# Path stage of a graph-network kernel: four of ten tiles' messages are summed by TensorE in PSUM

## What was changed

The messages of tiles 0 to 5 of each group are added by VectorE as before; for tiles 6 to 9 TensorE multiplies the product by the identity and accumulates in four PSUM banks at the path's segment. The ring of products has six buffers in place of four. The banks are opened and closed by zero matmuls, and ScalarE copies them into the message tiles. The same-row sums of the group before are issued on TensorE behind every fourth path. W is transposed ahead of the first group, into other banks, and a copy of it is kept. In the last group ScalarE's copies stand between its carries.

```diff
# GpSimd: clear only the tiles that VectorE adds to
-                pool.memset(msg[g % 2][:, 0:SIZES[g] * D], 0.0).then_inc(S["group_zeroed"], 1)
+                pool.memset(msg[g % 2][:, 0:VT * D], 0.0).then_inc(S["group_zeroed"], 1)
...
# TensorE
+            def tile_sum(t):
+                at = (t - t // GT * GT) * D
+                if t % GT >= VT:
+                    pe.wait_ge(S["big_out"], PT * (t // GT) + t % GT - VT + 1)
+                sum_tile(t, t, [msg[t // GT % 2][:, at + h * H:at + h * H + H] for h in range(2)], t // 4)
...
+            def open_or_close(first):
+                for b in range(4):
+                    mm = pe.matmul(p_big[:, b * D:(b + 1) * D], zero_l, zero_r, start=first, stop=not first)
+                return mm
+
+            pe.wait_ge(S["w_loaded"], 16)
+            pe.wait_ge(S["cols_ready"], 4)
+            for k in range(KD):
+                for c in range(KD):
+                    mm = pe.transpose(p_w[k][:, c * P:(c + 1) * P], wload[:, c, k * P:(k + 1) * P], ident[:])
+                mm.then_inc(S["wt_psum"], 1)
+            pe.wait_ge(S["path_ready"], 1)
+            words = [pe.alloc_register(f"peword{w}") for w in range(NPATH // 2)]
+            pe.load(words, path_w)
             for g in range(NG):
-                if g == 1:
-                    (the same wait and transposes of W)
-                for t in range(STARTS[g], ENDS[g]):
-                    at = (t - STARTS[g]) * D
-                    sum_tile(t, t, [msg[g % 2][:, at + h * H:at + h * H + H] for h in range(2)], t // 4)
+                if g:
+                    pe.wait_ge(S["big_out"], PT * g)
+                open_or_close(True)
+                for n in range(NPATH):
...
+                    pe.wait_ge(S["path_step"], 2 * NPATH * g + max(2 * n, 1))
+                    pe.matmul(p_big[:, bass.ds(to, PT * EXT)], ident[:], prod[(NPATH * g + n) % RING][:, VT * EXT:GT * EXT],
+                              start=False, stop=False).then_inc(S["added"], 1)
+                    if g and n % 4 == 3 and n < 4 * GT + 8 and n > 8:
+                        if n == 11:
+                            pe.wait_ge(S["w_kept"], KD)
+                        tile_sum((g - 1) * GT + (n - 8) // 4)
+                if g == NG - 1:
+                    tile_sum(STARTS[g])
+                open_or_close(False).then_inc(S["big_closed"], 1)
+            for t in range(STARTS[-1] + 1, ET):
+                tile_sum(t)
...
# ScalarE
+                if g < NG - 1:
+                    act.wait_ge(S["big_closed"], g + 1)
+                for c in range(PT if g < NG - 1 else 0):
+                    act.copy(msg[g % 2][:, (VT + c) * D:(VT + c + 1) * D].rearrange("p (r s) -> p r s", s=EXT),
+                             p_big[:].rearrange("p (r t s) -> p r t s", t=PT, s=EXT)[:, :, c, :]).then_inc(S["big_out"], 1)
                 act.wait_ge(S["path_done"], ENDS[g])
                 for t in range(STARTS[g], ENDS[g]):
                     at = (t - STARTS[g]) * D
+                    c = t - STARTS[g] - 1
+                    if g == NG - 1 and 0 <= c < PT:
+                        act.wait_ge(S["big_closed"], NG)
+                        (the same copy of tile c)
                     if t:
                         carry(t, t, 0, [msg[g % 2][0:1, at + h * H:at + h * H + H] for h in range(2)])
...
# VectorE
                 def product(n):
+                    if n % 2 == 0 and NPATH * g + n >= RING:
+                        dve.wait_ge(S["added"], NPATH * g + n - RING + 2)
...
-                    to = part(msg[k], to_seg[n], size)
+                    to = part(msg[k], to_seg[n], VT)
                     dve.wait_ge(S["path_step"], GROUP_STEPS * g + (2 * n + 1))
-                    dve.tensor_tensor(to, to, prod[n % 4].rearrange("p (t s) -> p t s", s=EXT)[:, 0:size, :], ALU.add
+                    dve.tensor_tensor(to, to, prod[(NPATH * g + n) % RING].rearrange("p (t s) -> p t s", s=EXT)[:, 0:VT, :], ALU.add
                                       ).then_inc(S["path_step"], 1)
```

More of the change, by code:

```diff
@@ L103, in build @@
         msg_tiles = arena[:, 4 * GW:6 * GW]
+        RING = 6
+        PT = 4
+        VT = GT - PT
         w_at = 6 * GW + 16
         prod_at = w_at + KD * D
-        prod = [arena[:, prod_at + k * GT * EXT:prod_at + (k + 1) * GT * EXT] for k in range(4)]
-        coef_at = prod_at + 4 * GT * EXT
+        prod = [arena[:, prod_at + k * GT * EXT:prod_at + (k + 1) * GT * EXT] for k in range(RING)]
+        coef_at = prod_at + RING * GT * EXT
         coef = arena[:, coef_at:coef_at + NPATH]
@@ L119, in build @@
         dst_b = arena[:, dst_at:dst_at + QB]
-        apart = arena[:, dst_at + QB + 1:dst_at + QB + 1 + BATCH * P]
-        assert dst_at + QB + 1 + BATCH * P <= NT * D
+        assert dst_at + QB <= NT * D
+        w_kept = arena[:, w_at:w_at + KD * D].rearrange("p (k q) -> p k q", k=KD)
         wload = arena[:, w_at:w_at + KD * D].rearrange("p (c i) -> p c i", c=KD)
@@ L142, in build @@
         assert 4 * KD * D + 4 * KD * P <= 2 * ET * P
+        apart = xT[:].rearrange("p k c q -> p (k c q)")[:, 0:BATCH * P]
         ident = sb("ident", [P, P], F32)
@@ L188, in build @@
         p_z = [bank("p_z0"), bank("p_z1")]
-        p_sum = [bank("p_sum0"), bank("p_sum1")]
-        p_misc = bank("p_misc")
-        p_tab = bank("p_tab")
+        p_big = es.enter_context(nc.psum_tensor("p_big", [P, 4 * D], F32))
+        p_sum = [p_big[:, 0:D], p_big[:, D:2 * D]]
+        p_misc = p_big[:, 2 * D:3 * D]
+        p_tab = p_big[:, 3 * D:4 * D]
         H = D // 2
@@ L199, in build @@
         p_out = p_t + p_z + p_sum
-        p_w = [p_misc, p_tab] + p_sum
+        p_w = p_t + p_z
         gamma_c, beta_c = (p_sum[0][:, k * KD:(k + 1) * KD] for k in (2, 3))
@@ L214, in build @@
             "carry0", "rank_step", "row_numbers", "rows_ready", "cols_psum", "same16_step", "same16_ready",
-            "acc_zeroed", "negb_ready", "rows_v", "table_sent", "reloaded", "table_float", "away_ready", "table_clear", "summed", "first_edges", "rows_again", "first_src", "b_loaded", "src0_psum", "src0_ready",
+            "acc_zeroed", "negb_ready", "rows_v", "table_sent", "reloaded", "table_float", "away_ready", "table_clear", "w_kept", "added", "big_closed", "big_out", "summed", "first_edges", "rows_again", "first_src", "b_loaded", "src0_psum", "src0_ready",
         )}
@@ L572, in sum_tile @@
                 same_products(t, j, 0, rows)
-            for g in range(NG):
-                if g == 1:
[L576 to L581, removed]
-                for t in range(STARTS[g], ENDS[g]):
-                    at = (t - STARTS[g]) * D
-                    sum_tile(t, t, [msg[g % 2][:, at + h * H:at + h * H + H] for h in range(2)], t // 4)
+            def tile_sum(t):
[3 more added lines that the diff above has]
+                sum_tile(t, t, [msg[t // GT % 2][:, at + h * H:at + h * H + H] for h in range(2)], t // 4)
@@ new lines, in _ @@
+            zero_l = ident0[0:1, 0:P // 2].bitcast(BF16)
+            zero_r = ident0[0:1, 0:P].bitcast(BF16).unsqueeze(1).broadcast_to([1, 2, 2 * P])
+            def open_or_close(first):
[8 more added lines that the diff above has]
+                mm.then_inc(S["wt_psum"], 1)
@@ new lines, in _ @@
+            pe.wait_ge(S["path_ready"], 1)
+            words = [pe.alloc_register(f"peword{w}") for w in range(NPATH // 2)]
+            pe.load(words, path_w)
+            word = {}
+            for g in range(NG):
+                if g:
+                    pe.wait_ge(S["big_out"], PT * g)
+                open_or_close(True)
+                for n in range(NPATH):
+                    if n % 2 == 0:
+                        word[0] = pe.snap(words[n // 2], min_val=0, max_val=EXT * SEGS ** 6 - 1)
+                    to = pe.snap((word[0] >> (4 * (3 * (n % 2) + 2) - 2)) & ((SEGS - 1) * PT * EXT), min_val=0,
+                                 max_val=(SEGS - 1) * PT * EXT)
+                    pe.wait_ge(S["path_step"], 2 * NPATH * g + max(2 * n, 1))
[8 more added lines that the diff above has]
+                open_or_close(False).then_inc(S["big_closed"], 1)
@@ L585, in _ @@
+            for t in range(STARTS[-1] + 1, ET):
+                tile_sum(t)
             pe.wait_ge(S["table_float"], 1)
-            pe.wait_ge(S["W_lo_ready"], KD)
             pe.transpose(p_tab[:, 0:NT], tab_rows, ident[0:NT, 0:NT]).then_inc(S["table_sum"], 1)
@@ L702, in _ @@
             act.wait_ge(S["consts"], 6)
-            act.activation(msg[0].rearrange("p (a q) -> p a q", q=P), ones[:].unsqueeze(1).broadcast_to([P, GT * KD, P]),
+            act.activation(msg[0][:, 0:VT * D].rearrange("p (a q) -> p a q", q=P), ones[:].unsqueeze(1).broadcast_to([P, VT * KD, P]),
                            ACT.Copy, scale=0.0).then_inc(S["first_group_zeroed"], 1)
@@ L755, in _ @@
                 same_matrix(STARTS[g], STARTS[g], 0)
-                if g == 1:
+                if g == 0:
                     for k in range(KD):
@@ L759, in _ @@
```

(14 more changed lines are left out.)

## What the kernel has to compute

```python
# first layer, on edges: 64 paths
x1 = x[src].reshape(-1, 16, 32)
x2 = edge_attr.reshape(-1, 16, 32)
i1, i2, i3 = path_indices.T
contrib  = coeffs[None, :, None] * x1[:, i1, :] * x2[:, i2, :]
edge_out = zeros(E, 16, 32).at[:, i3, :].add(contrib)
x = layernorm(x + zeros(N, 512).at[dst].add(edge_out.reshape(E, 512)))
# second layer: sum of x[src] by dst, Linear(W, b), relu, batch norm
x = layernorm(x + layer2(x, src, dst, W, b, gamma, beta))
```

## Baseline

| what | us |
|---|---|
| median of 3 runs | 847.07 (847.05 to 848.42) |
| the profiled execution's own time | 843.7 |
| its span in the profile | 841.9 |
| busy DVE, PE, ACT | 717.2, 603.0, 443.0 |
| first product of the path stage starts | 24.0 |
| last product starts | 255.2 |
| the 16 transposes of W start | 111.6 to 114.9 |

### One profiled run, no edit

The page is one execution under the profiler, slowest core; times in us unless marked ns, Lnnn a source line. Parts: engine busy times, 40 slices in busy tenths (PEclk is TensorE's granted clock), DMA queues, the critical chain, the costliest instruction groups (busy, mean ns, idle before and its releaser), DMA issues.

```text
span 841.9 us, 14355 instructions
## 1 busy us (share of the span) xinstructions
PE 603.0 (72%) x2241; PEld 384.1 (46%) x2241; DVE 717.2 (85%) x1741; ACT 443.0 (53%) x977; POOL 368.7 (44%) x373
## 2 busy tenths in 40 slices
PE   0000632615407398999999999996799999999996
PEld 0000532504305276777777777774466543333332
DVE  2899999999992378999999999997678679889887
ACT  2310541423504456777777677775588525555555
POOL 6787786785202222222222222221456373454540
PEclk9999975866857699999999999999899999999998
DMA  7930862943704566777776777763799779999995
GB/s 253 366 121 7 280 215 52 295 154 78 237 1 138 173 211 227 241 251 243 252 245 231 242 247 242 243 243 138 231 281 291 249 221 311 307 310 310 310 314 201
DMA packets 96827, 188.64 MB, mean 224 GB/s; under 512 B 18042, under 2 KB 18248, under 8 KB 96398
## 3 DMA queue, kind: packets, MB, share of 16 engines
q1 hardware_dynamic: 59662, 112.15, 38.5%
q0 software_dynamic: 25856, 55.58, 22.5%
q10 hardware_dynamic: 11264, 20.49, 6.4%
HBM read 129.16 MB, written 83.78 MB: 253 GB/s over the span
## 4 chain that ended last, share of the span: by engine, by line
DVE 30%; issue 22%; PE 14%; DMA 13%; DVEq 12%; ACT 7%; POOL 1%; ACTq 1%; SPq 1%; POOLq 0%
DVE stat L1012 10%; DVEq L977 6%; DVE arena L977 5%; DVE acc L1070 4%; DMA ring<-sum,node_row 4%; ACT sq L805 4%; PE p_tab L631 3%; DMA ring<-in_x 3%; DVEq L985 3%; DVE arena L985 3%; DVE arena L1137 2%; PE p_z L561 2%; PE p_t L561 2%; DMA ring<-z_d,cols_i 2%; DMA sum<-ring 2%
## 5 line engine op out<-in xcount | busy, mean ns | idle before, releaser
L447 POOL DMA_INDIRECT ring<-sum,node_row x79 | 81.3, 1029 | 214.7 <-DMA ring<-in_x 198.0
L977 DVE SCALAR_TENSOR_TENSOR arena<-arena 128x320 f32 x256 | 139.4, 546 | 8.7 <-DMA arena<-in_x,src_i 4.2
L985 DVE TENSOR_TENSOR arena<-arena 128x320 f32 x256 | 123.4, 482 | 3.2 <-DVE arena L985 1.9
L613 PE MATMUL p_z<-W_lo,x_hi 128*128 128x512 f32 (+1 forms) x316 | 124.5, 394 | 0.0
L612 PE MATMUL p_z<-W_hi,x_hi 128*128 128x512 f32 (+1 forms) x316 | 124.5, 394 | 0.0
L447 POOL DMA_INDIRECT arena<-sum,node_row x79 | 78.9, 999 | 85.3 <-DVE arena L1137 54.4
L801 ACT ACTIVATE stdv<-mv,epsc 128x1 f32<-128x1 f32 (+1 forms) x158 | 46.5, 294 | 122.6 <-DVE mv L1016 122.5
L561 PE MATMUL p_t<-arena,same 128*128 128x256 f32 x80 | 25.5, 449 | 116.8 <-ACT arena L720 88.5
L609 PE MATMUL p_z<-W_hi,x_lo 128*128 128x512 f32 (+1 forms) x316 | 92.8, 416 | 17.9 <-DVE x_lo L1035 13.9
L561 PEld LDWEIGHTS p_t<-arena,same 128*128 128x128 f32 x80 | 17.4, 224 | 121.3 <-issue 89.6
L609 PEld LDWEIGHTS p_z<-W_hi,x_lo 128*128 128x128 f32 (+1 forms) x316 | 53.4, 188 | 40.6 <-issue 33.2
(11 more groups left out here) (181 smaller groups left out, 1319.6 us busy)
## 6 DMA issues: line engine op xcount, KB each, us to landing
ring<-in_x SPq DMA_DIRECT2D x78, 256.0 KB, 2.7
x_d<-ring SPq DMA_DIRECT2D x78, 256.0 KB, 2.6
z_d<-arena SPq DMA_DIRECT2D x78, 256.0 KB, 2.0
ring<-x_d SPq DMA_DIRECT2D x78, 256.0 KB, 4.8
sum<-ring SPq DMA_DIRECT2D x60, 256.0 KB, 4.2
out<-xT ACTq DMA_DIRECT2D x26, 256.0 KB, 4.7
out<-WT ACTq DMA_DIRECT2D x26, 256.0 KB, 4.7
out<-acc ACTq DMA_DIRECT2D x26, 256.0 KB, 4.6
```

The costliest lines, as they stand in the source:

```text
L447: pool.indirect_dma_start(dest, None, table, bass.IndirectOffsetOnAxis(index[0:rows, at:at + 1], 0), **bounds).then_inc(done, 16)
L613: mm = pe.matmul(p_z[k][0:rows, :], x1_hi[:, k, c, 0:rows], W_lo[:, c, :], start=False, stop=(c == KD - 1))
L977: dve.scalar_tensor_tensor(prod[n % 4].rearrange("p (t s) -> p t s", s=EXT)[:, 0:size, :], part(x_src[k], src, size), coef[:, n:n + 1], pa ...
L985: dve.tensor_tensor(to, to, prod[n % 4].rearrange("p (t s) -> p t s", s=EXT)[:, 0:size, :], ALU.add).then_inc(S["path_step"], 1)
```

## Expected

VectorE was taken to bound the path stage, its products and adds running without idle time at 0.86 us a pair. Terms: 847 + 20 (stall) + 4 (group changes) + 2 (tail) - 15 (shorter adds) = 858 us, between 838 and 873.

## On the chip

The edit cost 1.2% of the run time.

| | us |
|---|---|
| before, median | 847.75 (847.05 to 853.46) |
| after, median | 859.75 (855.52 to 860.96) |
| ratio after / before | 1.0125, 95% interval 1.008 to 1.017 |
| the profiled execution after, its span | 859.18, 857.4 |

The change makes the kernel slower by about 12 us, 1.25%. Page of the kernel after, the costliest groups of the path stage; VectorE's add answers to the earlier trace rows. Columns: line, engine, operation, tiles and shapes, count, then busy us, mean ns, and idle us before with its releasers.

The account below looks back on a forecast made before the run.

Parts of the forecast that it names:

- The stall: Path stage start: VectorE waits at its seventh product for W's load and TensorE's transposes, some 20 us, all on the path.
- The gain: VectorE's adds, 320 to 192 columns: at most 36 us in all, about 0.06 us a pair, 15 us, expected.
- a third to a half: Share of the at most 36 us from shorter adds that was expected, since VectorE's sequencer has little slack.
- the new wait: VectorE's wait at every second product: adds to its sequencer's work, within the small share taken; no separate size.
- The three changes of group: Path stage: copies and zeroing of PSUM take about 6 us each, five products cover 4 to 5; 4 us in all.
- The tail: End of the path stage: a closing and a copy ahead of the carries add 2 us.

## Looking back

### Why the prediction held, and what was mis-sized

The kernel took 859.75 us, 12 more than before; 858 was forecast. The main cause of the slowdown is one new wait on the critical path: TensorE now transposes W before it sums the first path, W lands at 42 us, and VectorE, which may run only six products ahead, stands still for 19.4 us from 28.6 us on. With the transposes moved behind the fortieth path, and nothing else altered, the kernel took 841.15 us, 18.6 less, and was 1% faster than before the change: VectorE's wait for the transposes shrank to 0.4 us.

Point by point, for the path stage:

- **The stall was forecast at 20 us, from W's landing at 42.5 and 3.4 us of transposes.** It was 19.4. It was put on the path because the trace of before showed VectorE without idle time there. The moved transposes confirm it in the main: with them VectorE's last product started 19.3 us earlier and the node stage's first statistics 16.2 us earlier, so about 3 us of the stall came back behind the last product.
- **The gain was taken as 15 us of a possible 36, because a product started just behind its register arithmetic.** A pair went from 0.86 us to 0.80 on the mean; over 256 pairs that is 15. Two runs show that the reason was right. With adds of only 32 columns a pair still took 0.77 us; with adds of 192 columns and segments fixed in the program, so without register arithmetic, it took 0.73. With adds of 192 columns, registers, and no TensorE at all it took 0.796. The size is another matter: "a third to a half" was chosen and not worked out from the register operations, so that it came out this near is luck. The part of the argument that put some blame on the new wait was too much: that wait is worth about 0.01 us a pair at most. In the middle of a group TensorE did come near VectorE's pace where its granted clock was 0.50 (busy 9.4 of 10 us from 85 to 95), but VectorE waited for it there only once, 0.4 us; where the clock was 1.00, TensorE sat idle for about 0.3 us before many of its sums, waiting for VectorE.
- **The three changes of group were forecast at 4 us in all; VectorE's waits there came to 6.1.** This is the term that was mis-sized, by what it left out. The two figures it was made of held: closing, copies and opening, forecast at 6 us, took 5.8 at each change, and the products that cover them, forecast at 4 to 5 us, covered 4.6 (97.6 to 102.2 at the first change; six products and not five). But VectorE's seventh product of the group waits beyond the opening, for the new group's first two sums (1.2 us), and started another 0.5 us behind them; against that, closing began 0.9 us before VectorE's first product. That is 0.8 us more at each change. The level of the clock matters here too: the four zero matmuls took 1.8 to 1.9 us at a granted clock of 0.50, against 1.2 us at the start of the stage, where the clock was 1.00.
- **The tail was forecast at 2 us; from last product to first statistics it grew by 1.3.**

The sum in the trace: stall 19.4, changes of group 6.1 and the one wait within a group 0.4, less 15 for the shorter pairs, is about 11. VectorE's own steps from one group to the next also took 0.2 us less each, and the last product came 10.3 us later; with the tail, 11.6. The forecast was made up of nearly the same terms, but its nearness to the measured time is also in part luck: waits that were 2.5 us longer than forecast were in part offset by a stall and a tail that were each 0.6 to 0.7 us shorter. The profiled executions differ by 15.5 us. The remaining 3.9 lie behind the first statistics; the profiled execution of before was itself 4 us faster than the median of its runs, and the medians differ by 12.0.

The Trainium skill, "Vector Engine (DVE) Microarchitecture Reference", section 1.2, says that every instruction on VectorE's queue, simple arithmetic included, goes through its sequencer's full dispatch. No run here shows the dispatch itself; the trace shows that the register operations of the product's line take 40 ns (plain) and 77 ns (fused) at the median, 4.5 of them to a product.

### What to carry to other kernels

When a second engine is put into the loop of the engine that bounds a stage, look at everything that stands ahead in the second engine's program: a wait that was harmless behind the stage becomes the start of the stage, and a small ring hands it on. Before a cut in columns is priced, hold the instruction's start against the end of its register arithmetic in the chain of waits; if they touch, the columns are only part of the price. Price short serial steps between engines at the clock that those stretches are granted, and count with them the first work behind them that the waiting engine needs.

### What the runs showed of the hardware that was not expected

In the kernel with adds of 192 columns and segments fixed in the program, VectorE's instructions of two SBUF inputs follow each other with no pause, and four of GpSimd's indirect DMAs in the path stage took 16 to 22 us each. GpSimd's timeline around the first two, and below it VectorE's:

```profile
51.81 1.30 POOL L447 DMA_INDIRECT ring<-in_x,cols_i  x1 [0.17 <-issue]
53.42 17.98 POOL L447 DMA_INDIRECT ring<-in_x,cols_i  x1 [0.31 <-issue]
71.70 1.25 POOL L447 DMA_INDIRECT ring<-in_x,cols_i  x1 [0.30 <-issue]
...
103.25 15.78 POOL L472 DMA_INDIRECT tab_d<-row_ids,cols_i  x1 [0.30 <-issue]
```

```profile
69.77 0.53 DVE L975 SCALAR_TENSOR_TENSOR arena<-arena 128x320 f32<-128x320 f32 x1
70.23 0.73 DVE L983 TENSOR_TENSOR arena<-arena 128x192 f32<-128x192 f32 x2
71.12 0.48 DVE L993 MEMSET arena<- 1x512 f32 x1 [0.16 <-DVE arena L983]
...
117.83 0.74 DVE L983 TENSOR_TENSOR arena<-arena 128x192 f32<-128x192 f32 x2
```

The first ends at 71.40, behind the group's last add, which ended at 70.96; the second at 119.03, behind the group's last add, which ended at 118.57. The other two, of 19.4 and 21.9 us, also ended 0.4 us behind the last add of a group. GpSimd is late with the next group, and VectorE waits for it:

```profile
DVE arena L975 <- POOL arena L467: 72.5, 2, 42.6
```

With register arithmetic between the same instructions no indirect DMA in the path stage took over 1.4 us. That fits a reading in which VectorE's small pauses let GpSimd through; no run tested the pauses by themselves. The Trainium skill, "SBUF — State Buffer", section "Who interferes with whom", says that a VectorE instruction with two SBUF inputs contends with a GpSimd instruction that reads SBUF, and calls the port pair that they share an exclusive lock. These four DMAs, which read their row numbers from SBUF, would fit that. The same section reports that `tensor_tensor` did not stall DMA in a probe; here DMAs were held for 16 to 22 us while products and adds ran, and the measurement decides. Most indirect DMAs in the same stretch took 0.9 to 1.4 us, though, and why just these four were held was not tried.
